# Reordering the start of a transformer block: where the second weight chunk's low parts, the mask and the first z tile are made

## The edit

Chunk 1 of the query and key weights: VectorE makes its high parts in two halves, ScalarE copies the chunk into two PSUM banks that the warm-up used, and VectorE subtracts from there. TensorE puts the second half of that chunk's last term behind the transpositions of x. GpSimd makes the mask behind the gathers, and the load of chunk 2 waits for it; chunk 3's load waits for the third gather instead of the fourth. The second selection's exponentials come ahead of the second wvo chunk on ScalarE, VectorE takes the copy of the first selection's product and one more output-weight low part, GpSimd makes the first z tile's scale earlier, and VectorE normalises that tile ahead of two low parts.

```diff
-            sp.wait_ge(gathers_asked, 1)
+            sp.wait_ge(mask_ready, 2)
             pair(raw_qk, wqk, 2, qk_loaded)
             sp.dma_start(spos_f[:, :, :], spos).then_inc(spos_loaded, 16)
-            sp.wait_ge(gathered[NT - 1], 16)
+            sp.wait_ge(gathered[2], 16)
             pair(raw_qk, wqk, 3, qk_loaded)
             for c in range(NT):
                 pair(raw_vo, wvo, c, vo_loaded)
             sp.dma_start(gam[:, :], gamma).then_inc(affine_loaded, 16)
             sp.dma_start(bet[:, :], beta).then_inc(affine_loaded, 16)
-            sp.wait_ge(wqk_lo_ready, NT - 2)
+            sp.wait_ge(wqk3_lo_ready, 1)
             sp.wait_ge(chunk0_lo_ready, 2)
+            sp.wait_ge(chunk1_copied, 2)
             sp.wait_ge(wqk2_lo_ready, 2)
             sp.dma_start(raw_f[:, :, :], ffn_w.rearrange("(c p) n -> p c n", p=P)).then_inc(fw_loaded, 16)
...
-                pool.memset(mask_f[:, :], 0.0).then_inc(consts, 1)
...
-                pool.wait_ge(consts, 8)
+                pool.wait_ge(consts, 7)
...
-                pool.affine_select(out=mask_f[:, :], in_=mask_f[:, :], compare_op=ALU.is_ge, fill=MASKED,
...
-            def tell_gathers_asked():
-
-                pool.memset(asked[:, :], 0).then_inc(gathers_asked, 1)
+            def mask():
+
+                pool.memset(mask_f[:, :], 0.0).then_inc(mask_ready, 1)
+                pool.wait_ge(mask_ready, 1)
+                pool.affine_select(out=mask_f[:, :], in_=mask_f[:, :], compare_op=ALU.is_ge, fill=MASKED,
+                                   base=0, pattern=[[-1, P]], channel_multiplier=1).then_inc(mask_ready, 1)
...
+            def z_scale(g):
+
+                rows = LN_GROUPS[g]
+                n = g * LN_STEPS
+                lone_wait(pool, h_moments, rows.stop)
+                pool.tensor_scalar(vz[:, rows], mv_h[:, rows, 1], 1.0 + EPS, EPS * EPS, ALU.mult, ALU.add)\
+                    .then_inc(ln_step, 1)
+                pool.wait_ge(ln_step, n + 1)
+                pool.tensor_tensor(scale_z[:, rows], vz[:, rows], minus_half[:, rows], ALU.pow).then_inc(ln_step, 1)
...
-                lone_wait(pool, h_moments, rows.stop)
-                pool.tensor_scalar(vz[:, rows], v, 1.0 + EPS, EPS * EPS, ALU.mult, ALU.add).then_inc(ln_step, 1)
-                pool.wait_ge(ln_step, n + 1)
-                pool.tensor_tensor(scale_z[:, rows], vz[:, rows], minus_half[:, rows], ALU.pow).then_inc(ln_step, 1)
+                if g:
+                    z_scale(g)
...
-            tell_gathers_asked()
+            mask()
             conv_lo_part()
             wqk2_lo_part(1)
             wqk2_lo_part(0)
             tok_h()
             wvo_lo_part(0, 1)
             wvo_lo_part(0, 0)
-            wvo_lo_part(1, 1)
+            z_scale(0)
...
+            def chunk1_copy(a):
+
+                act.wait_ge(qk_loaded[1], 16)
+                act.wait_ge(warmed_up, 1)
+                copy(tr[a][:, :], raw_qk[:, 1, a, :]).then_inc(chunk1_copied, 1)
...
-            def tok_ext(n):
-                act.wait_ge(ext_ps, n + 1)
-                copy(h[:, 2 * n + 1, :], tok[1 - n][:, :]).then_inc(h_ready[2 * n + 1], 1)
+            def tok_ext():
+                act.wait_ge(ext_ps, 2)
+                copy(h[:, 3, :], tok[0][:, :]).then_inc(h_ready[3], 1)
...
-            weight_hi(raw_qk, wqk_hi, 1, qk_loaded, wqk_hi_ready)
+            chunk1_copy(1)
+            chunk1_copy(0)
...
             tok_sel(0)
+            tok_exp_rows(1, tok[0][:, :].rearrange("p (j e) -> p j e", j=NT))
             weight_hi(raw_vo, wvo_hi, 1, vo_loaded, wvo_hi_ready)
-            tok_exp_rows(1, tok[0][:, :].rearrange("p (j e) -> p j e", j=NT))
-            tok_ext(0)
             weight_hi(raw_vo, wvo_hi, 2, vo_loaded, wvo_hi_ready)
             tok_sel(1)
             weight_hi(raw_vo, wvo_hi, 3, vo_loaded, wvo_hi_ready)
             for n in range(NT):
                 qk_hi_part(n)
-            tok_ext(1)
+            tok_ext()
...
-                    pe.matmul(tr[1][:, 0:P], q_t[:, 0, 0:P], q_t[:, 0, 0:P], start=True, stop=True)
+                    ins = pe.matmul(tr[1][:, 0:P], q_t[:, 0, 0:P], q_t[:, 0, 0:P], start=True, stop=True)
+                ins.then_inc(warmed_up, 1)
...
-            def qk_terms(c, terms):
-
+            def qk_terms(c, terms, tiles=range(NT)):
+
+                low = (chunk0_lo_ready, chunk1_lo_ready, wqk2_lo_ready)[c]
                 for n in terms:
                     l, r = ((wqk_hi, wqk_hi), (wqk_hi, wqk_lo), (wqk_lo, wqk_hi))[n]
                     if n == 0:
-                        pe.wait_ge(wqk_hi_ready, c + 1)
-                    elif c == 2:
-                        pe.wait_ge(wqk2_lo_ready, n)
-                    elif c == 0:
-                        pe.wait_ge(chunk0_lo_ready, n)
+                        pe.wait_ge(chunk1_hi_ready if c == 1 else wqk_hi_ready, 2 if c else 1)
                     else:
-                        pe.wait_ge(wqk_lo_ready, c)
+                        pe.wait_ge(low, n)
                     if c == 0 and n == 0:
                         pe.wait_ge(wk0_hi_ready, 1)
-                    for j in range(NT):
+                    for j in tiles:
...
-                        pe.wait_ge(wvo_lo_ready if c < 2 else wo_lo_ready, 2 * c + 1 if c < 2 else c - 1)
+                        pe.wait_ge(wo_lo_ready if c else wvo_lo_ready, max(c, 1))
                     if pair == 0 and n == 2:
-                        pe.wait_ge(wvo_lo_ready, 2 * c + 2 if c < 2 else c + 3)
+                        pe.wait_ge(wvo_lo_ready, c + 2)
...
-            qk_terms(1, (0, 1, 2))
-            pe.wait_ge(consts, 10)
+            qk_terms(1, (0, 1))
+            qk_terms(1, (2,), range(0, 2))
+            pe.wait_ge(consts, 8)
             tok_x()
+            qk_terms(1, (2,), range(2, 4))
...
+            def mask_part():
+                dve.wait_ge(mask_ready, 2)
...
-            def wqk_lo_part(c):
-                dve.wait_ge(wqk_hi_ready, c + 1)
-                dve.wait_ge(gathers_asked, 1)
-                sub(wqk_lo[:, c, :, :], raw_qk[:, c, :, :], wqk_hi[:, c, :, :]).then_inc(wqk_lo_ready, 1)
+            def chunk1_hi_part(a):
+
+                dve.wait_ge(qk_loaded[1], 16)
+                dve.tensor_copy(wqk_hi[:, 1, a, :], raw_qk[:, 1, a, :]).then_inc(chunk1_hi_ready, 1)
+
+            def chunk1_lo_part(a):
+
+                dve.wait_ge(chunk1_copied, 2 - a)
+                dve.wait_ge(chunk1_hi_ready, 2 - a)
+                sub(wqk_lo[:, 1, a, :], tr[a][:, :], wqk_hi[:, 1, a, :]).then_inc(chunk1_lo_ready, 1)
+
+            def wqk3_lo_part():
+                dve.wait_ge(wqk_hi_ready, 3)
+                sub(wqk_lo[:, 3, :, :], raw_qk[:, 3, :, :], wqk_hi[:, 3, :, :]).then_inc(wqk3_lo_ready, 1)
...
+            def tok_ext():
+                dve.wait_ge(ext_ps, 1)
+                dve.tensor_copy(h[:, 1, :], tok[1][:, :]).then_inc(h_ready[1], 1)
...
-            wqk_lo_part(1)
+            chunk1_hi_part(1)
+            chunk1_hi_part(0)
+            chunk1_lo_part(1)
+            chunk1_lo_part(0)
             tok_xs()
             tok_x_lo(0)
             tok_x_lo(1)
             tok_xs_max()
             tok_softmax(0)
             spos_lo_part()
-            wqk_lo_part(3)
+            wqk3_lo_part()
             h_statistics(1, 0)
             h_means(1, 0)
+            tok_conv_max()
             tok_sel_lo(0)
-            tok_conv_max()
             h_statistics(2, 2)
+            mask_part()
+            tok_ext()
             tok_softmax(1)
+            wo_lo_part(1)
             h_statistics(3, 1)
             wo_lo_part(2)
             tok_sel_lo(1)
             h_means(3, 1)
             h_means(3, 2)
             wo_lo_part(3)
+            normalise(0)
             qk_lo_part(0)
             qk_lo_part(1)
-            normalise(0)
             qk_lo_part(2)
             h_statistics(4, 3)
             h_means(4, 3)
```

More of the change, by code:

```diff
@@ L71, in program @@
         spare = sb("spare", [P, E])
-        asked = sb("asked", [P, 1], I32)
         pos_sb = sb("pos_sb", [P, NT, E])
@@ L168, in program @@
         conv_loaded = sem("conv_loaded")
-        gathers_asked = sem("gathers_asked")
+        mask_ready = sem("mask_ready")
         spos_loaded = sem("spos_loaded")
@@ L188, in program @@
         wqk_hi_ready = sem("wqk_hi_ready")
-        wqk_lo_ready = sem("wqk_lo_ready")
+        wqk3_lo_ready = sem("wqk3_lo_ready")
+        warmed_up = sem("warmed_up")
+        chunk1_hi_ready = sem("chunk1_hi_ready")
+        chunk1_copied = sem("chunk1_copied")
+        chunk1_lo_ready = sem("chunk1_lo_ready")
         chunk0_copied = sem("chunk0_copied")
@@ L326, in constants @@
                 pool.memset(x_lo[:, 0:PAD].bitcast(F32), 0.0).then_inc(consts, 1)
-                pool.wait_ge(consts, 8)
+                pool.wait_ge(consts, 7)
                 pool.affine_select(out=ident[:, :], in_=ident[:, :], compare_op=ALU.not_equal, fill=1.0,
```

(10 more changed lines are left out.)

## What the kernel has to compute

```python
x = emb_table[ids] * sqrt(128) + positions          # 512 x 128, gathered
x = x.T
xc = conv1d(pad(x), conv_w) + conv_b                # three taps, causal
y0 = concat([x,  einsum('jt,jk->kt', softmax(x, over channels),  spos0)])
y1 = concat([xc, einsum('jt,jk->kt', softmax(xc, over channels), spos1)])
h = concat([y0, y1])                                # 512 x 512
n = layernorm(h);  a = layernorm(n) * gamma + beta
h = h + n + causal_attention(a @ Wq, a @ Wk, a @ Wv) @ Wo
n2 = layernorm(h)
h = h + int8_feed_forward(n2, quantised(ffn_w), ffn_b)
```

## Baseline

| | |
|---|---|
| time, median of 3 (lowest, highest) | 92.14 us (92.00, 92.31) |
| time of the profiled execution | 91.6 us |
| its span on the slowest core, 6 | 89.7 us |
| spans of the eight cores | 87.1 to 89.7 us |
| granted TensorE clock of the cores | 0.985 to 1.000 |
| busy share of PE, DVE, ACT, POOL | 90%, 68%, 51%, 57% |
| chain that ended last, by engine | PE 56%, DMA 19%, POOL 8%, ACT 6% |

### One profiled run, no edit

One profiled execution on the slowest core, in us unless ns is written; L12 is line 12 of the kernel. 1 busy time (PEld: TensorE's weight loads), 2 busy tenths in 40 slices (PEclk: granted clock), 3 DMA queues, 4 the chain that ended last, 5 costly groups with the idle time before them and its releaser, 6 DMA issues.

```text
span 89.7 us, 1364 instructions; the slowest of 8 cores (87.1 to 89.7 us)
## 1 busy us (share of the span) xinstructions
PE 80.4 (90%) x471; PEld 66.5 (74%) x471; DVE 60.9 (68%) x117; ACT 45.6 (51%) x99; POOL 51.4 (57%) x79
## 2 busy tenths in 40 slices
PE   5989686999969989999999999999999999998800
PEld 5977475987848868887799979889999866864500
DVE  0115446298658779897999399778547737889760
ACT  4056207876698928666182102431269448558300
POOL 5557405964898978879600800079853702686850
PEclk9999999999999999999999999999999999999998
DMA  0888184989994000000000000000000000030045
GB/s 0 246 239 247 35 259 90 292 208 385 359 335 146 7 0 4 0 4 4 7 0 0 0 0 0 0 7 0 0 0 0 0 0 0 0 117 0 0 161 190
DMA packets 4246, 7.50 MB, mean 84 GB/s; under 512 B 960, under 2 KB 2000, under 8 KB 4240
## 3 DMA queue, kind: packets, MB, share of 16 engines
q1 hardware_dynamic: 3792, 6.76, 23.8%
q0 software_dynamic: 160, 0.27, 1.7%
q10 hardware_dynamic: 288, 0.39, 1.5%
HBM read 6.37 MB, written 1.05 MB: 83 GB/s over the span
## 4 chain that ended last, share of the span: by engine, by line
PE 56%; DMA 19%; POOL 8%; ACT 6%; issue 3%; DVE 2%; SPq 1%; DVEq 0%; POOLq 0%
PE acc L711 13%; PE acc L834 13%; DMA raw_vo<-in_wvo 10%; PE acc L811 6%; PE tr L860 6%; DMA xs<-in_emb,idx 5%; POOL wvo_lo L374 4%; DMA idx<-in_x_idx 4%; POOL xs L343 3%; PE tok L860 3%; PE acc L936 3%; PE acc L889 3%; PE acc L881 3%; PE acc L882 3%; ACT wvo_hi L490 2%
## 5 line engine op out<-in xcount | busy, mean ns | idle before, releaser
L490 ACT ACTIVATE wqk_hi<-acc 128x512 fp32r<-128x512 f32 x8 | 4.8, 598 | 13.2 <-PE acc L834 6.8
L374 POOL TENSOR_TENSOR wvo_lo<-raw_vo,wvo_hi 128x512 fp32r<-128x512 f32 x6 | 8.7, 1461 | 2.8 <-ACT wvo_hi L490 2.8
L711 PE MATMUL acc<-zt_hi,qk_hi 128*128 128x256 f32 x32 | 9.2, 286 | 0.0
L711 PE MATMUL acc<-zt_hi,qk_lo 128*128 128x256 f32 x32 | 9.0, 281 | 0.0
L711 PE MATMUL acc<-zt_lo,qk_hi 128*128 128x256 f32 x32 | 9.0, 281 | 0.0
L414 POOL TENSOR_SCALAR raw_qk<-raw_qk 128x512 f32<-128x512 f32 x4 | 3.2, 796 | 7.1 <-issue 7.1
L562 ACT ACTIVATE zt<-tok,bet,gam 128x128 f32<-128x128 f32 x16 | 6.0, 459 | 2.4 <-PE tok L823 2.4
L1003 DVE TENSOR_TENSOR wqk_lo<-acc,wqk_hi 128x512 fp32r<-128x512 f32 x8 | 5.3, 671 | 1.9 <-ACT wqk_hi L490 1.9
L834 PE MATMUL acc<-vo_hi,zt_hi 128*128 128x512 f32 x16 | 6.4, 399 | 0.0
L834 PE MATMUL acc<-vo_lo,zt_hi 128*128 128x512 f32 x16 | 6.3, 396 | 0.0
L834 PE MATMUL acc<-vo_hi,zt_lo 128*128 128x512 f32 x16 | 6.3, 396 | 0.0
(11 more groups left out here) (193 smaller groups left out, 253.8 us busy)
## 6 DMA issues: line engine op xcount, KB each, us to landing
raw_vo<-in_wvo SPq DMA_DIRECT2D x4, 512.0 KB, 9.6
raw_qk<-in_wqk SPq DMA_DIRECT2D x3, 512.0 KB, 4.7
raw_qk<-in_ffn_w SPq DMA_DIRECT2D x1, 1024.0 KB, 8.8
out<-raw_vo SPq DMA_DIRECT2D x3, 256.0 KB, 2.1
raw_qk<-in_wqk ACTq DMA_DIRECT2D x1, 256.0 KB
raw_qk<-in_wqk SPq DMA_DIRECT2D x1, 256.0 KB, 4.4
pos_sb<-in_pos SPq DMA_DIRECT2D x1, 256.0 KB
fb_bc<-in_ffn_b SPq DMA_DIRECT2D x1, 256.0 KB, 9.0
```

Source lines behind the costliest of these rows:

```text
L374: pool.tensor_tensor(wvo_lo[:, c, a, :], raw_vo[:, c, a, :], wvo_hi[:, c, a, :].bitcast(F32), ALU.subtract).then_inc(wvo_lo_ready, 1)
L490: return act.activation(dst, src, ACT.Copy, **kw)
L711: ins = pe.matmul(out_ap, l, r, start=(n == 0), stop=(n == len(terms) - 1))
```

## A guess before measuring

TensorE has hardly any gap from about 33 us, so what its earlier waits lose should reach the end: 0.2 - 0.2 + 0.5 + 0.2 = 0.7 us gained, predicting 91.4 us, 8 times in 10 between 90.5 and 92.2.

## On the chip

Run time went down by 1.3%.

Beside the kernel before, the changed kernel took 91.0 us (median of 4 executions, 90.63 to 92.54) against 92.22 us (92.00 to 92.53). The ratio is 0.987, with a 95% interval of 0.982 to 0.992: 1.2 us faster.

The account below looks back on a forecast made before the run.

Parts of the forecast that it names:

- The second selection: TensorE's 0.7 us wait for it: exponentials no longer stand behind the second value/output chunk's load, 0.5 us back.
- The first selection's low part: On VectorE, now behind the maximum: part of the second selection's 0.7 us is lost to it, 0.5 us expected back.
- The z tile: TensorE's 0.2 us wait for the first z tile goes wholly.
- The convolution's start: On TensorE, at about 14.6 instead of 14.85 us, as the convolution's low part still needs the last gathered rows: 0.2 us gained.
- The loss through chunk 2's load: Load waits for the mask behind the gathers, some 0.5 us later, with ScalarE's first exponentials behind it: 0.2 us lost.
- The casts beside the gathers: Casts on VectorE beside the gathers' issue may add a little to the loss; no size given.

Follow-up runs that it names:

- the first group of four kernels: Run on one chip: later half alone (92.02, 92.25 us), early half alone (92.18), changed kernel with selection's part undone (91.74), with z tile's part undone (92.30).

## Afterwards

### Why the prediction was right, and where its steps were not

The forecast was 91.4 us between 90.5 and 92.2, faster with a chance of 0.64; measured were 91.0 us against 92.22 before, and on a second chip 91.94 against 92.28. The forecast gain of 0.7 us lies between the 1.2 us of the first chip and the 0.3 us of the second, where the interval of the ratio (0.991 to 1.001) holds 1.

The main cause of the gain is the later half of the change, the second selection's order and the first z tile: alone, on the second chip, the kernel took 91.46 against 92.28 us (ratio 0.991, interval 0.987 to 0.995), a larger gain than that of the whole change there. Its forecast part of the sum was 0.5 + 0.2 = 0.7 us, its own run gave 0.82. The early half is the rest of the change: chunk 1's parts made sooner, the transpositions of x inside its products, the mask behind the gathers and the two load waits. On the first chip the later half did not run alone. There the traces point the same way: between the two slowest cores the stretch from the end of the low part of chunk 3 (the last query/key weight chunk) to the first z tile fell from 11.61 to 10.80 us, while the mean core gained nothing (88.4 and 88.3 us). What the gain is, is a slowest core nearer to the others. Over the executions on the second chip it was 1.45 us behind the mean core before and 0.93 us with the later half alone.

**The second selection, forecast 0.5 us.** The wait and its reason were right: ScalarE's exponentials stood behind a value/output weight chunk that lands late on some cores, and TensorE's products waited for them, before on two of eight cores (0.5 and 0.7 us). The size held in one comparison of two. With this part added to the z tile's, the time fell from 92.06 to 91.46 us, the slowest core by 0.63 us and the mean core by 0.13 us. Added to the early half alone it gave 92.30 against 92.18 us: no core of those two traces waited for the selection, and only the price was left. That price the forecast put too small and in the wrong place. VectorE now makes one more low part of the output weights, TensorE's weight loads wait 0.3 and 0.5 us for it, and the stretch is 10.8 instead of 10.4 us on every core whose loads are in time. The first selection's low part, which the forecast named as the cost, showed as 0.2 to 0.3 us of waiting on TensorE's weight load and no wait of its products. The part also takes a low part off GpSimd. How much of the gain is the selection's order and how much is that, no run separates.

**The z tile, forecast 0.2 us.** Right on the cores whose loads were in time: alone it shortened the stretch from 10.64 to 10.37 us there. By time it gave 0.22 us (92.28 to 92.06, ratio 0.998, interval 0.994 to 1.002), which is not clear of the noise. The forecast missed that GpSimd's two early instructions, 0.8 us of its time, delay its low parts: on the two cores whose first value/output chunk was 0.9 to 1.0 us late TensorE's products waited 0.2 us and its weight loads 0.65 us for them, and the stretch was 11.8 us.

**The convolution's start, forecast 0.2 us earlier.** This step failed in size. It came 0.7 us earlier on average (9.68 to 8.98 us after the first gather's issue). The forecast had TensorE wait for the last gathered rows instead, and was read from one core, where these were summed at 13.40 us and TensorE reached the transpositions just then. On six of the other seven cores of the same trace those rows were there 1.2 to 1.8 us before TensorE's transpositions ended (on core 3 at 10.94 against 12.73 us). So there TensorE's own queue was the bound, with a wait of 0.3 to 1.0 us for chunk 1's high or low part in it on most cores. The change took most of that away, and TensorE waited for the last gathered rows on two of eight cores only (0.6 and 0.3 us).

**The loss through chunk 2's load, forecast 0.2 us.** The direction was right and the size too small. The load was asked for 5.5 instead of 4.9 us after the first gather's issue and landed at 9.35 instead of 8.87 us. Chunk 3 was asked for 0.5 us sooner and still landed 0.7 us later (13.26 instead of 12.59), behind chunk 2. The second chip has the same shift in both kernels with the early half. ScalarE, which had hardly waited for chunk 2, now waited on seven of eight cores, 0.4 to 1.4 us, and for chunk 3 on seven, up to 2.2 us, where it had been six and up to 1.1 us. It took chunk 2 at 9.37 instead of 9.27 us; chunk 3 came 0.4 us later, and its low part ended 0.26 us later than before. On four cores part of this is VectorE's subtraction beside GpSimd's addition, 1.3 to 2.2 us long instead of 1.2; on seven cores of before that addition had met a smaller subtraction. So the early half's 0.7 us and 0.26 us more were gone before chunk 3's products: its net in the trace is -0.26 us, where the forecast had 0.2 - 0.2 = 0. Gain and loss were both forecast far too small, 0.2 us each against 0.7 and 0.96. That they nearly cancelled is luck, and without it the sum would have been off.

**The casts beside the gathers.** The forecast left open whether they add a little. From the first gather's issue to the end of the last it was 4.7 us before and after on the first chip; on the second it was 4.7 us in the two kernels without the casts and 4.8 in the two with them.

What stays open. The early half alone was 0.5 us faster by time (91.79 against 92.28 us) though its mean core span fell by 0.1 us only, and the whole change was 0.5 us slower than the later half alone (91.94 against 91.46). The intervals of these ratios overlap, so whether the early half adds or takes is not shown, only that its lead does not reach chunk 3's products. With chunk 2 asked for directly behind the gathers the kernel took 91.14 against 92.83 us on a third chip; its trace shows chunk 3 no earlier than the changed kernel's on other chips, and the changed kernel did not run there, so what the load's delay costs in time is not shown. And the gain of the whole change differs by chip, 1.2 and 0.3 us; loads that land at other times on other cores may be why, which was not tried.

### What to carry to other kernels

This kernel ended with a core whose loads landed late, so read the waits of all cores: one that two of eight cores have can be worth more than one that all have, and work that waits for a load should not stand in an engine's list ahead of work whose input is there. When a stage is brought forward, look next at which load the stage behind it needs and when that is asked for: here 0.7 us were won and lost again within 8 us. A change that moves work to the busiest helper (VectorE, 61 to 64 us) pays on every core for what it saves on the slow ones, here 0.4 us of stretch, and where no core has the wait that it removes, the price is all that is left.

### What the runs showed of the hardware

A VectorE subtraction of 128x1024 with both inputs in SBUF took 1.2 us, and up to 2.3 us where GpSimd's addition of 128x512, also from SBUF, had started before it. In the trace of the changed kernel GpSimd's addition ran from 18.19 to 19.67 us and VectorE's subtraction ended at 20.75, 1.08 us after it, as if it had only begun then. In the kernel before, the same addition made a smaller subtraction of 128x256 take 1.45 instead of 0.5 us on seven of eight cores, and the large one was spared on all. On the eighth the small subtraction had started 0.2 us ahead of the addition: it took 0.49 us, and the addition 1.47 instead of 1.3. In the changed kernel the small one was spared on all cores and the large one was lengthened on four, by 0.1 to 1.0 us, so the price moved with the order of the work. The Trainium skill, "SBUF — State Buffer", section "Who interferes with whom", says that a VectorE instruction with two SBUF inputs contends with a GpSimd instruction that reads SBUF, and that issue order decides who blocks; the trace agrees in both.

VectorE's casts of 128x512 beside the gathers cost little. The issue of the fourth gather on GpSimd takes 0.94 us; on the four cores of the changed kernel's two traces where a cast had started 0.1 us before it, it took 1.11 to 1.14 us.

A load's landing moved with its asking. With chunk 2 asked for 0.6 us later, behind the mask, it landed 0.4 to 0.6 us later on both chips, and chunk 3, asked for sooner, came 3.6 to 3.9 us behind it in all six kernels of these chips.

With the load of chunk 2 asked for some 0.6 us later, behind the mask, the last gathered rows were summed 7.2 us after the first gather's issue in the two kernels that have this on the second chip, and 7.6 us in the two that do not. On the first chip both had 7.6, and in the first group of four kernels it was 8.2 to 8.4 us with it and 8.4 without. An effect of that size between a gather and the load behind it is suggested and not shown.
